# Projection and norm joined, first weights loaded one stage ahead, scatters tied to TensorE, residual adds by tile

**Trace summary.** How to read it: one execution, slowest core, us unless ns; L and a number is a source line. 1 busy time by engine, 2 the same in 40 slices (tenths; PEclk the granted TensorE clock), 3 DMA queues, 4 the chain that set the end, 5 groups by cost and what they waited for, 6 DMA issues and landing times. The chain is left out here.

```text
span 3996.9 us, 65456 instructions
## 1 busy us (share of the span) xinstructions
PE 3393.2 (85%) x22711; PEld 1571.2 (39%) x22711; DVE 2496.4 (62%) x4747; ACT 1948.8 (49%) x3904; POOL 1423.5 (36%) x674
## 2 busy tenths in 40 slices
PE   4999999525984899999999865899999997749996
PEld 1333333415773233333332343233333324447775
DVE  4777786373114778787777155777777761545564
ACT  1677778321112366575666443355555562413442
POOL 2010100253222322514343131366666664305454
PEclk7999999756986899999999787799999998869998
DMA  1000000276772000000000031000000000437445
GB/s 49 11 14 10 14 6 5 76 276 245 233 230 69 24 17 16 14 9 25 5 9 5 8 103 34 25 9 20 11 18 13 9 5 7 125 113 232 95 83 118
DMA packets 162874, 238.72 MB, mean 60 GB/s; under 512 B 35779, under 2 KB 132490, under 8 KB 155658
## 3 DMA queue, kind: packets, MB, share of 16 engines
q1 hardware_dynamic: 142362, 209.12, 16.3%
q0 software_dynamic: 19056, 24.88, 3.4%
q10 hardware_dynamic: 1152, 0.79, 0.1%
HBM read 136.16 MB, written 68.92 MB: 51 GB/s over the span
## 5 line engine op out<-in xcount | busy, mean ns | idle before, releaser
L1279 DVE TENSOR_REDUCE a_part_max<-a_wb 128x1 f32<-128x512 f32 (+1 forms) x2048 | 1161.7, 625 | 232.6 <-PE a_wb L1351 221.3
L1231 ACT ACTIVATE a_e<-a_sc 128x512 f32<-128x512 f32 (+1 forms) x1472 | 795.1, 599 | 693.9 <-PE a_sc L1385 685.9
L1351 PE MATMUL a_wb<-a_ks,a_qs 96*128 96x512 f16 (+1 forms) x2048 | 739.3, 372 | 26.3 <-DVEq L1259 9.6
L1190 POOL TENSOR_TENSOR a_part_sum<-a_part_sum,a_e 128x2048 f32<-128x2048 f32 x160 | 724.5, 4528 | 103.4 <-ACT a_e L1231 87.2
L1385 PE MATMUL a_sc<-a_qs,a_ks 97*128 97x512 f16 (+1 forms) x1472 | 545.2, 383 | 11.7 <-DMA a_qs<-a_neg_max 8.0
L771 DVE TENSOR_REDUCE xa_part_max<-xa_mx 128x2 f32<-128x802 f32 x512 | 471.8, 986 | 131.2 <-PE xa_mx L875 128.2
L707 ACT ACTIVATE xa_e<-xa_sc 128x512 f32<-128x512 f32 (+1 forms) x832 | 445.4, 597 | 127.8 <-PE xa_sc L862 120.0
L1351 PEld LDWEIGHTS a_wb<-a_ks,a_qs 96*128 96x128 f16 x2048 | 200.2, 98 | 621.3 <-DVE a_part_max L1279 451.2
L1408 PE MATMUL a_po<-a_e,a_v 128*32 128x512 f32 (+1 forms) x2432 | 324.0, 605 | 1.9 <-ACT a_dc L1202 1.0
L1179 POOL TENSOR_TENSOR a_em<-a_e,a_later 128x512 f32<-128x512 f32 x64 | 81.0, 1265 | 583.1 <-issue 365.8
L898 PE MATMUL xa_po<-xa_e,xa_v 128*32 128x256 f32 (+1 forms) x3328 | 269.2, 396 | 7.5 <-ACT xa_oc L757 2.6
(11 more groups left out here) (356 smaller groups left out, 4582.5 us busy)
## 6 DMA issues: line engine op xcount, KB each, us to landing
experts_w_up<-in_we SPq DMA_DIRECT2D x32, 1024.0 KB, 6.7
wall<-expert_halves SPq DMA_DIRECT2D x18, 1088.0 KB, 9.4
experts_w_down<-in_we SPq DMA_DIRECT2D x32, 512.0 KB, 6.2
a_qs<-a_stage SPq DMA_DIRECT2D x360, 32.0 KB, 1.8
moe_xr<-sorted_rows SPq DMA_DIRECT2D x79, 136.5 KB, 2.1
a_ks<-a_stage SPq DMA_DIRECT2D x336, 32.0 KB, 1.9
choose_whole<-in_wm SPq DMA_DIRECT2D x18, 544.0 KB, 8.8
expert_halves<-choose_cut SPq DMA_DIRECT2D x18, 544.0 KB, 7.7
```

What stands on the lines that cost most here:

```text
L1190: pool.tensor_tensor(part_sum[:, :, :], part_sum[:, :, :], tile, ALU.add).then_inc(pool_added, 1)
L1231: act.activation(e[:r, m % ering, j, :], sc[(HG * m + j) % NSC][:r, :], ACT.Exp, scale=scale).then_inc(exp_done, 1)
L1279: dve.tensor_reduce(part_max[:, j, t, k:k + 1], src[:, :mxw], AX.X, ALU.max).then_inc(unit_taken, 1)
L1351: last = pe.matmul(dst[:, :mxw], qs[:STACK, j, n % NQ, P * t:P * t + P], ks[:STACK, g % 2, j, mxs[k]:mxs[k] + mxw], start=True, stop=True)
```

**Old kernel.**

| what | value |
| --- | --- |
| median of 3 runs (lowest, highest) | 4019.79 us (4008.96, 4030.66) |
| time of the profiled execution | 3998.75 us |
| its span, first to last instruction | 3996.9 us |
| mean granted TensorE clock | 0.908 of full speed |
| busy: TensorE matmul, VectorE, ScalarE, GpSimd | 3393.2 (85%), 2496.4 (62%), 1948.8 (49%), 1423.5 us (36%) |

**Reference program.**

```python
x = x + L0_xattn(layernorm(x), ctx, ctx)       # 16 heads; out @ Wo + bo
x = x + L0_ffn(layernorm(x))                   # 32 experts with 80 tokens each, router with 6 statistics of x
xx = layernorm(x)
def mha(x, y, causal):                         # 16 heads of 32
    xn, yn = ln(x), ln(y)
    x_out = x + attend(xn, yn, causal) @ li1_w + li1_b
    h = gelu(ln3(x_out) @ li2_w + li2_b)       # 256 -> 1024
    return x_out + h @ li3_w + li3_b           # 1024 -> 256
z = ln1(xx); z = z + mha(z, z, causal=True)
z = ln2(z);  z = z + mha(z, ctx, causal=False)
x = x + z
x = x + L1_ffn(layernorm(x))                   # 16 routed experts, 4 for each token, and 2 shared ones
```

**Change tried.**

`project_norm` takes the place of `project_out` and the norm behind it: GpSimd puts residual plus bias into the target ahead of the products, VectorE adds each tile's product, takes its statistics and normalises four tiles at a time, and TensorE transposes them between the later products. Beside it, it loads and splits the feed-forward's two weights. The output weights are loaded during the attention (`extra`), the first weights of an attention during the norm ahead of it (`loads`), and x comes in four parts. `gelu_ffn` splits all tokens first, and GpSimd's residual adds go tile by tile after that. The bias of the gate is loaded one phase earlier. In `moe` the scatters of tile t wait for TensorE's unit 2t - 2, and the sums' start value is stored in two parts, the first 12 tiles after 24 units.

```diff
--- before.py
+++ after.py
@@ load_constants @@
-            sp.dma_start(x_sb[:, :, :], a["x"].rearrange("o (t p) d -> p (o t) d", p=P)).then_inc(loaded, 16)
-            sp.wait_ge(loaded, 32)
+            sp.wait_ge(loaded, 16)
@@ layernorm: x comes in parts, other loads go behind it @@
+        def _(sp):
+            if source is not None:
                 tokens = source.rearrange("(t p) d -> p t d", p=P)
                 for i in range(NCH):
                     x = slice(TPC * i, TPC * i + TPC)
                     sp.dma_start(src[:, x, :], tokens[:, x, :]).then_inc(arrived[i], 16)
-
-        if affine is not None:
-            @block.sync
-            def _(sp):
-                for i in range(2):
-                    sp.dma_start(gains[i][:, :], affine[i]).then_inc(gains_loaded, 16)
+            for target, part in loads:
+                sp.dma_start(target, part).then_inc(loaded, 16)
+            if loads:
+                sp.wait_ge(loaded, 16 * len(loads))
@@ attention (first layer; wqs, wks, wvs and extra are now arguments) @@
-            weights(0)
-            weights(1)
...
+                if u == ("turn", 0):
+                    for target, part in extra:
+                        sp.dma_start(target, part).then_inc(extra_loaded, 16)
...
@@ attention_stacked (second layer, likewise) @@
-            sp.dma_start(wks[:, :, :, :], wk.rearrange("g p k n -> p g k n")).then_inc(w_loaded["k"], 16)
-            sp.dma_start(wqs[:, :, :, :], wq.rearrange("g p k n -> p g k n")).then_inc(w_loaded["q"], 16)
-            sp.dma_start(wvs[:, :, :, :], wv.rearrange("g p k n -> p g k n")).then_inc(w_loaded["v"], 16)
...
+                if u == ("turn", 0):
+                    for target, part in extra:
+                        sp.dma_start(target, part).then_inc(extra_loaded, 16)
...
-                if u in (("k", 0, 0), ("q", 0), ("v", 0, 0)):
-                    pe.wait_ge(w_loaded[u[0]], 16)
@@ project_out becomes project_norm @@
-def project_out(nc, name, ot, wo_dram, bias_dram, res, dst):
+def project_norm(nc, name, ot, wo, bias_dram, res, dst, xn, outs, ident, weights=()):
...
+        LOW_AT = (9, 13)
 
         @block.sync
         def _(sp):
-            sp.dma_start(wo[:, :, :], wo_dram).then_inc(w_loaded, 16)
             sp.dma_start(bias[:, :], bias_dram).then_inc(bias_loaded, 16)
+            for i, (w, _) in enumerate(weights):
+                sp.dma_start(whole[i][:, :, :], w).then_inc(whole_loaded[i], 16)
+
+        @block.gpsimd
+        def _(pool):
+            pool.wait_ge(bias_loaded, 16)
+            for t in range(NT):
+                pool.tensor_tensor(dst[:, t, :], res[:, t, :], bias[:, :], ALU.add).then_inc(based, 1)
 
         @block.tensor
         def _(pe):
-            pe.wait_ge(w_loaded, 16)
+            def turn(c):
+                pe.wait_ge(ready, TPC * (c + 1))
+                for k in range(KC):
+                    i = KC * c + k
+                    if i >= 4:
+                        pe.wait_ge(taken, i - 3)
+                    for j in range(TPC):
+                        last = pe.transpose(tp[:, i % 4, P * j:P * j + P], xn[:, TPC * c + j, P * k:P * k + P], ident[:, :])
+                    last.then_inc(turned, 1)
+
             for t in range(NT):
                 if t >= 4:
                     pe.wait_ge(summed, t - 3)
                 for g in range(NG):
                     last = pe.matmul(y[t % 4][:, :], ot[:, g, P * t:P * t + P], wo[:, g, :], start=(g == 0), stop=(g == NG - 1))
                 last.then_inc(y_ready, 1)
+                if t >= 2 * TPC and t % TPC == 0:
+                    turn(t // TPC - 2)
+            turn(NCH - 2)
+            turn(NCH - 1)
 
         @block.vector
         def _(dve):
-            for t in range(NT):
+            dve.memset(eps[:, :], EPS).then_inc(eps_set, 1)
+
+            def add(t):
                 dve.wait_ge(y_ready, t + 1)
-                dve.tensor_tensor(dst[:, t, :], y[t % 4][:, :], res[:, t, :], ALU.add).then_inc(summed, 1)
-
-        @block.gpsimd
-        def _(pool):
-            pool.wait_ge(bias_loaded, 16)
-            for t in range(NT):
-                pool.wait_ge(summed, t + 1)
-                pool.tensor_tensor(dst[:, t, :], dst[:, t, :], bias[:, :], ALU.add).then_inc(biased, 1)
-
-
-def gelu_ffn(nc, a, name, xt, w2_dram, w3_dram, b2, b3_dram, xo, adds, dst, tokens, blank_tiles, zeroes):
+                dve.wait_ge(based, t + 1)
+                dve.tensor_tensor(dst[:, t, :], y[t % 4][:, :], dst[:, t, :], ALU.add).then_inc(summed, 1)
+
+            def spread(c):
+                x = slice(TPC * c, TPC * c + TPC)
+                dve.wait_ge(std_ready, c + 1)
+                dve.reciprocal(rstd[:, x], std[:, x]).then_inc(rstd_ready, 1)
+
+            def normalise(c):
+                dve.wait_ge(rstd_ready, c + 1)
+                for t in range(TPC * c, TPC * c + TPC):
+                    dve.tensor_scalar(xn[:, t, :], dst[:, t, :], mv[:, t, 0:1], rstd[:, t:t + 1],
+                                      ALU.subtract, ALU.mult).then_inc(ready, 1)
+
+            for step in range(NT + 5):
+                if step < NT:
+                    add(step)
+                if 0 <= step - 1 < NT:
+                    dve.wait_ge(summed, step)
+                    dve.bn_stats(stats[:, step - 1, :], dst[:, step - 1, :]).then_inc(stats_done, 1)
+                if 0 <= step - 2 < NT:
+                    dve.wait_ge(stats_done, step - 1)
+                    dve.bn_aggr(mv[:, step - 2, :], stats[:, step - 2, :]).then_inc(var_ready, 1)
+                if step >= TPC + 2 and step % TPC == 2:
+                    spread(step // TPC - 1)
+                    normalise(step // TPC - 1)
+                for i in range(len(weights)):
+                    if step == LOW_AT[i]:
+                        dve.wait_ge(w_high, i + 1)
+                        dve.tensor_tensor(weights[i][1][:, 1, :, :], whole[i][:, :, :], weights[i][1][:, 0, :, :],
+                                          ALU.subtract).then_inc(w_low, 1)
+
+        @block.scalar
+        def _(act):
+            def root(c):
+                x = slice(TPC * c, TPC * c + TPC)
+                act.wait_ge(var_ready, TPC * (c + 1))
+                act.activation(std[:, x], mv[:, x, 1], ACT.Sqrt, bias=eps[:, 0:1]).then_inc(std_ready, 1)
+
+            def take(c):
+                for k in range(KC):
+                    i = KC * c + k
+                    act.wait_ge(turned, i + 1)
+                    for target, g, b in outs:
+                        o = target[:, k, CH * c:CH * c + CH]
+                        if g is None:
+                            last = act.activation(o, tp[:, i % 4, :], ACT.Copy)
+                        else:
+                            last = act.activation(o, tp[:, i % 4, :], ACT.Identity, bias=b[:, k:k + 1], scale=g[:, k:k + 1])
+                    last.then_inc(taken, 1)
+
+            def high(i):
+                act.wait_ge(whole_loaded[i], 16)
+                act.activation(weights[i][1][:, 0, :, :], whole[i][:, :, :], ACT.Copy).then_inc(w_high, 1)
+
+            act.wait_ge(eps_set, 1)
+            for c in range(NCH):
+                root(c)
+                if c >= 1:
+                    take(c - 1)
+                if c < len(weights):
+                    high(c)
+            take(NCH - 1)
@@ gelu_ffn @@
-            sp.dma_start(w2[:, :, :], w2_dram).then_inc(w2_loaded, 16)
-            sp.dma_start(w3[:, :, :], w3_dram).then_inc(w3_loaded, 16)
...
-                if i:
-                    pool.wait_ge(based, i)
-                    pool.wait_ge(tokens_in, 16)
-                pool.tensor_tensor(xo[:, :, :], xo[:, :, :], add[:, :, :], ALU.add).then_inc(based, 1)
-            pool.wait_ge(based, len(adds))
+            pool.wait_ge(x_split, NCH)
             pool.wait_ge(b3_loaded, 16)
+            if tokens is not None:
+                pool.wait_ge(tokens_in, 16)
+            done = 0
             for t in range(NT):
-                pool.tensor_tensor(xo[:, t, :], xo[:, t, :], b3[:, :], ALU.add).then_inc(based, 1)
+                for i in range(len(adds) + 1):
+                    if i:
+                        pool.wait_ge(based, done)
+                    pool.tensor_tensor(xo[:, t, :], xo[:, t, :], adds[i][:, t, :] if i < len(adds) else b3[:, :], ALU.add).then_inc(based, 1)
+                    done += 1
 
         @block.tensor
...
-            act.wait_ge(w2_loaded, 16)
-            act.activation(w2p[:, 0, :, :], w2[:, :, :], ACT.Copy).then_inc(w_high, 1)
-            act.wait_ge(w3_loaded, 16)
-            act.activation(w3p[:, 0, :, :], w3[:, :, :], ACT.Copy).then_inc(w_high, 1)
...
-                dve.wait_ge(based, len(adds) + t + 1)
+                dve.wait_ge(based, (len(adds) + 1) * (t + 1))
                 dve.tensor_tensor(dst[:, t, :], y[t % 4][:, :], xo[:, t, :], ALU.add).then_inc(summed, 1)
...
-            split_tokens(0)
```

(142 more changed lines are left out.)

47 lines of the change are left out of this document (12 added, 35 removed).

**Predicted.** One engine after another was taken to bound the kernel where the change acts, with TensorE idle between stages. Terms 24 + 24 + 13 + 9 + 6 + 3 - 1 = 78 us gave 3943 us, range 3918 to 3968.

**Effect.**

| what | before | after |
| --- | --- | --- |
| median (lowest, highest), 4 runs each | 4025.22 us (4008.96, 4038.36) | 3897.65 us (3879.64, 3917.74) |
| profiled execution; its span | 3998.75; 3996.9 us | 3899.08; 3897.3 us |
| mean granted TensorE clock in it | 0.908 | 0.915 |

The account below looks back on a forecast made before the run.

Parts of the forecast that it names:

- Seams up to the first feed-forward matmul: Self-attention projection to first feed-forward matmul: joined norm and weight split fit under TensorE's tiles, 24 us earlier in each attention.
- 13 us for the first layer: First layer's projection, with no feed-forward behind it: 13 us gained.
- about 20: Norm and weight split share of each 24 us, after paying 2.6 us for moved transposes and about 6 of tail.
- Feed-forward behind its first matmul: Feed-forward after its first matmul in both attentions: the prediction's sum had no term for it.
- Gate bias and earlier store: Gate's bias load and the earlier store, on which GpSimd waited long: 3 us gained together.
- Opening and first weights: Opening with x in four parts: 9 us gained; weight waits before the attentions' first projections: about 3 us each.
- Tied scatters: Last tile's four scatters, 1.27 us each, land just before the first sorted tile is wanted: cost 1 to 2 us.
- The way named to no gain: Tied scatters stall TensorE in each of 16 tiles, 81 us, time 4023 us; chance of slower 0.015, within half a per cent 0.045.

**Why the prediction was right in its direction and wrong in its size.**

The change makes the kernel 3.1% faster (ratio 0.9686, 0.9626 to 0.9747), 4025.22 to 3897.65 us. The main cause is that the three stretches from an output projection to the end of what follows it (the norm and, in the second layer, the feed-forward) became shorter, by 13.8, 29.3 and 38.1 us, 81 of the 100 us between the two profiled executions. About 50 of the 81 are the join: with projection, norm and feed-forward weights put back as separate steps, and everything else kept, the kernel took 3947.38 us, 49.7 us more (51.4 more than a kernel launched in the same set, which lacks only the scatters' tie), and the three stretches 50.2 us more. The other 31 are the short residual adds, 18.8 us, and the output weights loaded early.

The forecast was 3943 us, 78 us less than before, and faster with a chance of 0.94 (78 from 4019.79 is 3942; the slip changes nothing). The direction and the mechanism of the joined steps held; the time lay 20 us below the range's lower end of 3918. Two terms of the sum were too small, by 27 us together. Point by point:

- **Seams up to the first feed-forward matmul: right, in part by luck.** "Some 24 us earlier" in each attention was measured as 23.5 and 25.0; 13 us for the first layer as 13.8. The loop of adding, statistics and normalising does fit under TensorE's time for a tile. But the forecast's own terms, 31.6 us between the last product and the first feed-forward matmul less 2.6 of transposes and 6 of tail, give 23 us and not the "about 20" that it put; the tail came to 9.7 us, and the two slips cancel. And 3.7 and 3.6 of the 23.5 and 25.0 us came with the short residual adds, not with the join, as the next point shows.
- **Feed-forward behind its first matmul: the step that failed.** The sum had nothing for it, as though it would run as before. It became 5.9 us shorter in the first attention and 13.0 in the second (92.2 and 99.4 before, 86.4 in both after). There GpSimd added the residual of 16 tiles in one instruction, once in the first attention and twice in the second, and the trace of before already showed what that does. Rows of GpSimd and VectorE in the first feed-forward of the kernel before, then of VectorE, GpSimd and TensorE in the second:

```profile
2324.96 9.61 POOL L1562 TENSOR_TENSOR a_xo<-a_xo,x 128x4096 f32<-128x4096 f32 x1
2330.82 5.90 DVE L1645 TENSOR_TENSOR a_ffn_w2p<-a_ffn_w,a_ffn_w2p 128x2048 f16<-128x2048 f32 x1 [4.93 <-ACT a_ffn_w2p L1608]
...
3424.12 9.90 DVE L1630 TENSOR_TENSOR a_ffn_xp<-a_xt,a_ffn_xp 128x1024 f16<-128x1024 f32 x1
...
3424.11 8.83 POOL L1562 TENSOR_TENSOR a_xo<-a_xo,x 128x4096 f32<-128x4096 f32 x1 [4.99 <-DMA x<-token_sums]
...
3441.58 7.61 PE L1579 MATMUL a_ffn_hp<-a_ffn_xp,a_ffn_w2p 128*128 128x512 f16 x24 [10.16 <-ACT a_ffn_hf L1617]
```

  In the second feed-forward a subtraction that takes 1.23 us elsewhere takes 9.90 beside an add of 8.83, and TensorE stands idle 10.16 us. In the first the add lies ahead of the first matmul and stretches the weight split there to 5.90 us; with the adds by tile and the split in the same place it took 2.29, and the first matmul came 3.7 us sooner. In that run, which had projection, norm and weight splits as separate steps, the feed-forward behind its first matmul took 89.6 and 90.5 us: of the 5.9 and 13.0 us, 2.6 and 8.9 come with the short adds, and 3.2 and 4.2 with the join, which takes the split of the second weight out of VectorE's order there. With the adds over all tiles put back alone, the two feed-forward stages took 11.2 and 19.4 us more than the 88.4 of the kernel after; with the adds by tile but started beside the token splits, the first stage took 2.3 us more. So it is the length of one GpSimd instruction that costs. The Trainium skill ("SBUF — State Buffer", section "Who interferes with whom") says that a VectorE instruction with two inputs on chip, or in a mode that uses both ports, and a GpSimd instruction that reads there shut each other out for a whole instruction. The trace agrees: with the adds over all tiles put back, a cast took 9.33 and a subtraction 9.71 us beside adds of 9.64 and 9.03.
- **Gate bias and earlier store: a term too small, by a factor of over three.** 3 us together were counted; the stretch with the bias became 7.8 us shorter, and 3.1 are put down to the store. The bias is a load of 8 KB, but VectorE waited 10.03 us for it before, since it had been issued behind four loads of 1088 KB on the same queue:

```profile
3560.40 0.42 DVE L2152 TENSOR_TENSOR gate_sfc<-m_sco,gate_gate_bias 128x256 f32<-128x256 f32 x1 [10.03 <-DMA gate_gate_bias<-in_rows]
```

  With the load put back alone, the wait was 8.20 us again and the stretch 7.6 us longer. The Trainium skill ("DMA: Bandwidth & Descriptors", section "Queues, rings and completion order") says that each transfer engine takes a queue's descriptors in the order of the ring; the 10.2 us from issue to landing agree, against 2.9 where the load stood ahead. Transfer engines shared with the large loads would look the same, and no run tells the two apart.
- **Opening and first weights: right.** 9 us were expected of the opening and 9.95 came; 6 us of the two attentions' weights, and their stretches are 2.96 and 2.74 us shorter.
- **Tied scatters: right, a little dearer.** 1 to 2 us of cost were expected; TensorE waits 2.24 us once, for the first sorted tile, and without the tie alone the shared units take 112.7 us in place of 115.0. The way named to no gain, a stall in each of 16 tiles, did not happen.

Put right, the terms that the prediction had or should have had come to about 105 us (9.95 + 13.8 + 23.5 + 5.9 + 25.0 + 13.0 + 5.7 + 7.8 + 3.1 - 2.3). That is 27 us more than the 78 of the forecast: 18.9 of the feed-forwards and 7.9 of the bias and the store. The profiled difference of 99.6 also has 3.6 us of the router's stretch, which lies within what that stretch varies by itself (441.0 to 452.9 us in six executions after the change and 445.0 before, measured to the issue of the norm's gains), and the 8.8 us lost in the first attention, whose matmuls the change leaves as they were. The median difference is 127.6 us, 50 more than forecast, and some 22 of these 50 have no term. Its interval reaches down to 102 us, and in a second set of launches the kernel after without the scatters' tie took 3896.02 us against 4011.20 of the kernel before, 115 us less; so how far the gain really lies above 105 stays open.

**What to carry to other kernels.**

Where an engine's row shows an operation at many times its usual length, look which instruction of another engine ended just before it did: here one long GpSimd add held VectorE, and TensorE behind it, for 9 to 10 us. Put back beside VectorE's splits, one such add made its stage 11.2 us longer; the same adds cut by tile, 2.3. Price a load by what has been issued on its queue ahead of it, not by its size alone: the same 8 KB landed after 10.2 us behind large loads and after 2.9 ahead of them. A chain of add, statistics and normalise by tile can hide under a projection: here it takes about 1.4 us of VectorE for a tile (0.42 + 0.42 + 0.17 + 0.35), under 1.84 us of matmuls, and what stays visible is the tail, 9.7 us from the last product to the next stage's first matmul where it had been 31.6.

**What the runs showed of the hardware that was not expected.**

The first attention runs the same 5656 matmuls in all traces, yet it took 687.0, 687.1, 687.5, 696.7, 697.2 and 703.7 us in the six executions with the new opening: the kernel after, and five kernels that have one other part of the change put back or altered. Its granted clock goes with it: 0.96 in the three shortest and 0.93 in the longest, the kernel after. There, in windows of 8 us (behind each window its length, then the columns that the first line names):

```profile
core 0: us, PE busy (x) PEld busy (x) DVE busy (x) ACT busy (x) POOL busy (x), PEclk, DMA share, GB/s
424.00:432.00 8.00, 7.95 (x82) 2.37 (x77) 6.96 (x9) 6.83 (x14) 0.00 (x0) 1.00 0.11 25
432.00:440.00 8.00, 7.90 (x67) 2.53 (x65) 3.95 (x5) 6.77 (x14) 1.76 (x3) 1.00 0.01 3
440.00:448.00 8.00, 7.71 (x66) 2.02 (x64) 7.28 (x8) 5.81 (x11) 0.48 (x2) 0.78 0.11 25
448.00:456.00 8.00, 8.00 (x48) 3.05 (x46) 3.99 (x6) 3.34 (x7) 0.00 (x0) 0.50 0.04 5
456.00:464.00 8.00, 8.00 (x46) 3.11 (x46) 4.51 (x6) 2.88 (x6) 0.00 (x0) 0.50 0.00 0
464.00:472.00 8.00, 8.00 (x66) 2.29 (x58) 5.05 (x7) 5.46 (x11) 1.77 (x2) 0.94 0.02 5
```

The clock falls from 2.4 to 1.2 GHz for over 16 us (granted clock 0.50 in two whole windows), though TensorE was busy 7.95 and 7.90 of 8 us in the two windows ahead of the fall and 7.71 in the window in which it comes; the matmuls in a window go from 66 to 46. In the run with the residual adds over all tiles put back, whose first attention has the same matmuls, the granted clock was 1.00 in the 40 us from 424.1, where the kernel after had 0.76. Why it falls in some executions was not tried. The router's stretch varies likewise, from 441.0 to 452.9 us; the cause was not looked into. The first attention's spread alone is worth 17 us on this kernel, more than several parts of the change, which is why single runs could not be compared by their totals and the stretches were.
